# Projections of attention B: two buffers of normalised and turned rows, a PSUM tile of its own for v, and q and k turned and split one side at a time

**Trace summary.** How to read it: one execution, slowest core, us unless ns; L and a number is a source line. 1 busy time by engine, 2 the same in 40 slices (tenths; PEclk the granted TensorE clock), 3 DMA queues, 4 the chain that set the end, 5 groups by cost and what they waited for, 6 DMA issues and landing times. The chain is left out here.

```text
span 3037.6 us, 29733 instructions; the slowest of 8 cores (3015.2 to 3037.6 us)
## 1 busy us (share of the span) xinstructions
PE 2216.8 (73%) x10468; PEld 792.5 (26%) x10468; DVE 2534.5 (83%) x3509; ACT 2367.1 (78%) x2101; POOL 911.3 (30%) x524
## 2 busy tenths in 40 slices
PE   5599999989545786676866767667676686676856
PEld 3122222254221222222222222222222222222213
DVE  3788887066558999999999999999999999999943
ACT  1077776500127899999999999999999999999991
POOL 0022222100010153362542624426244262452600
PEclk8589987699765898898988989889888898888987
DMA  2100000100120000000000000000000000000001
GB/s 66 27 12 17 17 18 12 32 0 1 36 63 21 11 1 11 11 1 11 2 9 11 1 11 9 2 11 1 11 11 1 11 1 11 11 1 1 1 0 40
DMA packets 28115, 39.69 MB, mean 13 GB/s; under 512 B 5824, under 2 KB 22976, under 8 KB 27968
## 3 DMA queue, kind: packets, MB, share of 16 engines
q1 hardware_dynamic: 27968, 37.79, 4.8%
HBM read 27.62 MB, written 9.96 MB: 12 GB/s over the span
## 5 line engine op out<-in xcount | busy, mean ns | idle before, releaser
L1427 POOL TENSOR_TENSOR ab_f<-ab_f 128x3072 f32<-128x3072 f32 (+2 forms) x150 | 794.7, 5307 | 1183.0 <-DVE ab_neg L1351 1183.0
L1280 PE MATMUL ab_psX<-ab_f,ab_per_right 128*128 128x512 f32 x768 | 433.6, 647 | 301.3 <-ACT ab_f L1457 301.1
L1345 DVE TENSOR_SCALAR ab_f<-ab_psC 128x1024 f32<-128x1024 f32 (+1 forms) x614 | 597.6, 1033 | 49.4 <-PE ab_psC L1251 26.3
L1361 DVE TENSOR_TENSOR ab_f<-ab_psC,ab_f 128x1024 f32<-128x1024 f32 (+1 forms) x615 | 590.7, 1033 | 5.5 <-PE ab_psC L1255 3.7
L1251 PE MATMUL ab_psC<-ab_qs,ab_ks 97*128 97x512 bf16 (+1 forms) x1024 | 393.1, 422 | 168.0 <-DVE ab_f L1345 93.9
L1466 ACT ACTIVATE ab_f<-ab_f 128x2048 f32<-128x2048 f32 x256 | 492.0, 1922 | 1.0
L1251 PE MATMUL ab_psC<-X 97*128 97x512 bf16 (+1 forms) x1024 | 380.2, 407 | 118.9 <-DVE ab_f L1345 85.0
L1443 ACT ACTIVATE ab_f<-ab_f 128x4096 f32<-128x4096 f32 x128 | 454.8, 3608 | 3.2 <-POOL ab_f L1427 2.3
L1475 ACT ACTIVATE ab_f<-ab_f 128x4096 f32<-128x4096 f32 x128 | 450.9, 3603 | 1.8 <-DVE ab_f L1361 1.6
L1255 PE MATMUL ab_psC<-ab_neg,ab_two 128*128 128x512 fp8e4 x1024 | 410.0, 400 | 0.0
L546 ACT ACTIVATE aa_pt<-aa_ps 128x512 f32<-128x512 f32 (+3 forms) x640 | 302.6, 546 | 126.3 <-PE aa_ps L573 124.3
(11 more groups left out here) (183 smaller groups left out, 2001.1 us busy)
## 6 DMA issues: line engine op xcount, KB each, us to landing
f_ew<-in_expert_w SPq DMA_DIRECT2D x4, 1024.0 KB
aa_q<-parts_a_q SPq DMA_DIRECT2D x32, 96.0 KB
aa_k<-parts_a_k SPq DMA_DIRECT2D x32, 96.0 KB
parts_b_q<-pb_part SPq DMA_DIRECT2D x24, 128.0 KB
parts_b_k<-pb_part SPq DMA_DIRECT2D x24, 128.0 KB
X<-in_x SPq DMA_DIRECT2D x4, 512.0 KB, 7.7
parts_a_q<-pa_part SPq DMA_DIRECT2D x24, 64.0 KB, 1.9
parts_a_k<-pa_part SPq DMA_DIRECT2D x24, 64.0 KB, 1.9
```

Of the source, the lines that this page charges most:

```text
L1280: nc.tensor.matmul(psX[k % 2][:], per_right[:], f[:, i, c:c + BANK], start=True, stop=False)
L1345: last = nc.vector.tensor_scalar(place_of(n)[:, a:b, :], cosine, CLIP, -CLIP, ALU.min, ALU.max)
L1361: last = nc.vector.tensor_tensor(place_of(n)[:, a:b, :], numerator, place_of(n)[:, a:b, :], ALU.mult)
L1427: nc.gpsimd.tensor_tensor(cols, cols, cols, ALU.mult).then_inc(squared, 1)
```

**Timings so far.**

| | before |
|---|---|
| time, median of 3 runs (us) | 3053.57 (3031.39 to 3102.31) |
| the profiled execution's own time (us) | 3039.31 |
| its span (us), of the slowest core | 3037.6 |
| VectorE busy, share of the span | 2534.5 us, 83% |
| ScalarE busy | 2367.1 us, 78% |
| TensorE matmul busy | 2216.8 us, 73% |
| GpSimd busy | 911.3 us, 30% |
| the stage, 782 to 873 us: PE, DVE, ACT, POOL busy (us) | 65.38, 52.33, 23.59, 8.39 |
| its tail and the next stage's start, 873 to 925 us | 5.06, 18.46, 4.75, 8.11 |

**Computes.**

```python
x = x + attn_a(layernorm(x), ...)          # (2, 2048, 256), 16 heads
x = x + ffn(layernorm(x), ...)             # 8 experts, the best one
x = x + attn_b(layernorm(x), ...)          # the stage changed lies at its head
x = x + ffn(layernorm(x), ...)

def attn_b(x, w_qkv, b_qkv, w_out, b_out):
    q, k, v = split(x @ w_qkv.T + b_qkv, 3)      # each 256 wide, 16 heads of 16
    q, k = q / max(|q|, 1e-12), k / max(|k|, 1e-12)   # per head
    cos = q @ k.T                                # per head, 2048 x 2048
    score = (1 + arccos(clip(cos))) ** -3.2
    ...                                          # normalise by row and column sums
    return probs @ v @ w_out.T + b_out
```

**Patch.**

`xn` and `xnT` get two buffers each, `psV` a tile of its own, and `psR` shrinks to one side (q or k), two banks. The unit q and k are turned, split and stored a side at a time. The orders on TensorE, ScalarE and VectorE are written out anew; the arithmetic stays. The diff is cut to tiles, orders and the waits that changed; `project_qk`, `take_qk`, `squares`, `root`, `copy_turned`, `sum_squares`, `inverse_norms` and `unit_vectors` hold the instructions of before.

```diff
-                xn = sb("pb_xn", [P, CH, C], ctx=ctx)
-                xnT = sb("pb_xnT", [P, KC, CW], ctx=ctx)
+                xn = [sb(f"pb_xn{i}", [P, CH, C], ctx=ctx) for i in range(2)]
+                xnT = [sb(f"pb_xnT{i}", [P, KC, CW], ctx=ctx) for i in range(2)]
...
-                psR = ps("pb_psR", [P, HB, CW], ctx=ctx)
-                psV = psT[:].rearrange("p k (t n) -> p (k t) n", n=C)
+                psR = ps("pb_psR", [P, HB // 2, CW], ctx=ctx)
+                psV = ps("pb_psV", [P, CH, C], ctx=ctx)
...
+                def side(s):
+                    return slice(s * HB // 2, (s + 1) * HB // 2)
...
                         for n in range(NCH):
                             for i, made in enumerate((high, mid, low)):
-                                sp.wait_ge(made, n + 1)
-                                for blk in range(HB):
+                                for s in range(2):
+                                    sp.wait_ge(made, 2 * n + s + 1)
+                                    for blk in range(s * HB // 2, (s + 1) * HB // 2):
...
+                        def high_part(m, s):
+                            act.wait_ge(unit_turned, 2 * m + s + 1)
+                            act.wait_ge(stored, m * (n_stores * 16))
+                            nc.scalar.activation(part[0][:, side(s), :], psR[:], ACT.Copy).then_inc(high, 1)
+
+                        def mid_part(m, s):
+                            act.wait_ge(rested, 2 * m + s + 1)
+                            nc.scalar.activation(part[1][:, side(s), :], rest[:, side(s), :], ACT.Copy).then_inc(mid, 1)
...
+                        copy_turned(0)
+                        for n in range(NCH + 1):
+                            m = n - 1
+                            if m >= 0:
+                                root(m)
+                                high_part(m, 0)
+                            if n + 1 < NCH:
+                                copy_turned(n + 1)
+                            if m >= 0:
+                                mid_part(m, 0)
+                            if n < NCH:
+                                squares(n)
+                            if m >= 0:
+                                high_part(m, 1)
+                                mid_part(m, 1)
...
+                                pool.wait_ge(mid, 2 * n + s + 1)
+                                nc.gpsimd.tensor_tensor(part[2][:, side(s), :], rest[:, side(s), :], part[1][:, side(s), :],
+                                                        ALU.subtract).then_inc(low, 1)
...
+                        def turn(n):
+                            pe.wait_ge(xnT_ready, n)
...
+                        def project_v(n, t):
+                            if n > 0:
+                                pe.wait_ge(v_taken, (n - 1) * CH + 2 * (t // 2) + 2)
...
+                        def turn_units(m, s):
+                            pe.wait_ge(unit_ready, m + 1)
+                            if 2 * m + s > 0:
+                                pe.wait_ge(rested, 2 * m + s)
...
+                        turn(0)
+                        for n in range(NCH):
+                            pe.wait_ge(xnT_ready, n + 1)
+                            for t in range(3):
+                                project_qk(n, t)
+                            if n > 0:
+                                turn_units(n - 1, 0)
+                            project_qk(n, 3)
+                            if n + 1 < NCH:
+                                turn(n + 1)
+                            project_v(n, 0)
+                            project_v(n, 1)
+                            if n > 0:
+                                turn_units(n - 1, 1)
+                            project_v(n, 2)
+                            project_v(n, 3)
+                        for s in range(2):
+                            turn_units(NCH - 1, s)
...
+                        normalise(0)
+                        dve.wait_ge(w_in, 32)
+                        for n in range(NCH + 1):
+                            m = n - 1
+                            if m >= 0:
+                                sum_squares(m)
+                            if n < NCH:
+                                if n >= 2:
+                                    dve.wait_ge(unit_turned, 2 * (n - 1))
+                                take_qk(n, 0)
+                            if m >= 0:
+                                inverse_norms(m)
+                            if n < NCH:
+                                take_qk(n, 1)
+                            if m >= 0:
+                                unit_vectors(m)
+                            if n < NCH:
+                                take_qk(n, 2)
+                                if n + 1 < NCH:
+                                    normalise(n + 1)
+                                take_qk(n, 3)
+                            if m >= 0:
+                                take_rest(m, 0)
+                            if n < NCH:
+                                take_v(n, 0)
+                                take_v(n, 1)
+                            if m >= 0:
+                                take_rest(m, 1)
+                            if n < NCH:
+                                take_v(n, 2)
+                                take_v(n, 3)
```

More of the change, by code:

```diff
@@ L977, in project_b_stage @@
                 unit_ready, unit_turned = sem("unit_ready"), sem("unit_turned")
-                high, rested, mid, rested2, low, stored = (sem(x) for x in ("high", "rested", "mid", "rested2", "low", "stored"))
+                high, rested, mid, low, stored = (sem(x) for x in ("high", "rested", "mid", "low", "stored"))
                 n_stores = 3 * HB
-                def batches(eng, beside):
-                    for c in range(NCH + 1):
-                        beside(c if c < NCH else None, c - 1 if c > 0 else None)
+                def side(s):
+                    return slice(s * HB // 2, (s + 1) * HB // 2)
                 with nc.Block() as block:
@@ L992, in _ @@
                             for i, made in enumerate((high, mid, low)):
-                                sp.wait_ge(made, n + 1)
-                                for blk in range(HB):
-                                    side, heads = "qk"[blk // 2], (blk % 2) * (H // 2)
-                                    dst = parts_b[side][heads:heads + H // 2, i, :, ds(n * CW, CW)]
-                                    sp.dma_start(dst, part[i][:, blk, :]).then_inc(stored, 16)
+                                for s in range(2):
+                                    sp.wait_ge(made, 2 * n + s + 1)
+                                    for blk in range(s * HB // 2, (s + 1) * HB // 2):
+                                        heads = (blk % 2) * (H // 2)
+                                        dst = parts_b["qk"[s]][heads:heads + H // 2, i, :, ds(n * CW, CW)]
+                                        sp.dma_start(dst, part[i][:, blk, :]).then_inc(stored, 16)
                         sp.wait_ge(stored, NCH * n_stores * 16)
@@ L1003, in _ @@
                     def _(act):
[L1004 to L1029, removed]
@@ L1031, in _, with copy_turned, root @@
-                        batches(act, beside)
+                        def copy_turned(n):
+                            act.wait_ge(turned, n + 1)
+                            nc.scalar.activation(xnT[n % 2][:], psT[:], ACT.Copy).then_inc(xnT_ready, 1)
+                        def root(m):
+                            act.wait_ge(summed, m + 1)
+                            nc.scalar.activation(norm[:], norm[:], ACT.Sqrt).then_inc(rooted, 1)
+                        def high_part(m, s):
+                            act.wait_ge(unit_turned, 2 * m + s + 1)
+                            act.wait_ge(stored, m * (n_stores * 16))
+                            nc.scalar.activation(part[0][:, side(s), :], psR[:], ACT.Copy).then_inc(high, 1)
@@ new lines, in mid_part, with squares @@
+                        def mid_part(m, s):
+                            act.wait_ge(rested, 2 * m + s + 1)
+                            nc.scalar.activation(part[1][:, side(s), :], rest[:, side(s), :], ACT.Copy).then_inc(mid, 1)
+                        def squares(n):
+                            act.wait_ge(qk_taken, n * CH + CH)
+                            act.wait_ge(summed, n)
+                            nc.scalar.activation(square[:], qk[n % 2][:], ACT.Square).then_inc(squared, 1)
+                        copy_turned(0)
@@ L1033, in _ @@
                     @block.gpsimd
                     def _(pool):
-                        for n in range(0, NCH):
-                            pool.wait_ge(mid, n + 1)
-                            nc.gpsimd.tensor_tensor(part[2][:], rest[:], part[1][:], ALU.subtract).then_inc(low, 1)
+                        for n in range(NCH):
[3 more added lines that the diff above has]
+                                                        ALU.subtract).then_inc(low, 1)
@@ L1043, in _ @@
```

(70 more changed lines are left out.)

**Outcome.** Change in run time: -0.58%.

The kernel after is a little faster: the ratio of its runs to those of before is 0.9942, 95% interval 0.9914 to 0.997, which is 17.6 us of 3033.63. The medians of all twenty runs on either side, 3033.64 and 3033.63 us, are no measure of it, since they hold runs in which a die ran at a lower clock; the ratio leaves those out.

A forecast was written before the change was run, and what follows sets the result against it. No engine is full in the projection stage; its ring waits until VectorE has taken v. Savings of 5.3 us in each of two chunks, 1.5, 0.5 and 3.5 make about 16 us: 3036 us, between 3012 and 3056.

The forecast's parts named there:

- within 2%: Whole kernel: time changes by no more than 2% either way, given chance 0.97; faster by more 0.02, slower by more 0.01.
- the credit given to the buffers and the bank: B's projection stage: two buffers and v's own bank let turning and copying fit beside v, some 8 us off a chunk.
- The clock: TensorE in the projection stage: may fall to its lower clock in new gaps, part of the about 3058 us case.
- the new one at 18 us: Projection stage: time between first projections of successive chunks falls from 23.5 to about 18 us, after part comes back.
- the two periods with the collision: Projection stage, two chunks whose normalisation lies under GpSimd's subtraction: 5.3 us saved in each.
- The period before them: Projection stage, the chunk before those two, where GpSimd had been idle: some 1.5 us saved.
- the start: Start of the projection stage: 0.5 us saved.
- From the last first projection to the end: Stage's tail: halves overlap, about half the 4.05 us subtraction and two store issues leave, some 3.5 us saved.
- The other way out: Projection stage: one turned bank stalls each side, TensorE's clock falls, extra steps add 5 us, about 3058 us; no separate chance.

**Why the prediction was right in its sum, and where it was wrong.**

The change made the kernel 0.6% faster, ratio 0.9942 (0.9914 to 0.997), or 17.6 us. The forecast was 16 us, half a per cent, and "within 2%"; the stage of the projections shrank from 118.0 to 100.7 us on the mean of the cores, so nothing outside it is needed to explain the time. The median of the runs after, 3033.64 us, lay in the range of 3012 to 3056 us. That it lies so near to the forecast of 3036 is luck: the forecast was counted down from 3053.57, the median of the first three runs before, and the median of twenty was 3033.63.

**The main cause is that the normalisation no longer waits behind GpSimd's subtraction, nor TensorE behind the normalisation.** With the subtraction of the kernel before merely held back until the tiles were normalised, the four tiles took 1.4 instead of 5.1 us and the stage 108.5 us, 9.5 less. With the normalisation moved between the takes of q and k, and one buffer and one shared tile as before, the stage took 105.7 us on the mean and 103.5 on the six cores whose matmuls ran undisturbed: 12 to 15 of the 17.3 us. The page SBUF — State Buffer of the Trainium skill, section "Who interferes with whom", says that an elementwise step of VectorE with a scalar can need the port pair that it shares with GpSimd, and that the one that issues second is then blocked until the first is done, while a reduction never contends; by that rule a tile of the normalisation that comes behind the subtraction's start waits out its 4.2 us. The trace agrees: the four tiles took 5.11 us under the subtraction and 1.37 without it, and a sum of squares 2.27 to 2.28 us either way.

**The step that failed is the credit given to the buffers and the bank.** The prediction said that two buffers and a tile of its own for v take some 8 us off a chunk, because turning and copying then fit beside v; it saw the normalisation under the subtraction, but gave that no term of its own. With the normalisation moved, TensorE kept busy in the gaps, and v still in the shared tile, the three periods (a period runs from one chunk's sum of squares to the next) were together 52.6 us, against 52.9 in the full change and 51.8 on its three cores with the clock at 1.00 throughout. With one buffer of normalised rows in the full change, its later periods stayed at 17.28. The tile of its own matters in the new order of VectorE, which takes the first q and k ahead of the inverse norms: with v put back into the shared tile there, the periods rose to 19.5, 22.3 and 22.1 us and the stage to 110.2. So the tile is needed for the order that was built, but the order of before reached nearly the same periods without it.

**The clock was priced on the wrong side.** The prediction had it as a danger in the new gaps. In fact TensorE's granted clock was 0.79 to 0.80 in the periods before, where the gaps around the turn dropped it; after, it was 1.00 in the second and third period on every core, and in the first 1.00 on three cores and 0.91 on five. The first two projections of a chunk fell from 6.3 and 6.5 to 3.6 us. With spare transposes in the gaps of the kernel before and nothing else changed, the periods lost 1.5, 2.0 and 2.2 us, so the clock is a second cause, smaller than the first; the two overlap, because with a shorter gap the clock came back on most cores without spare work. The Trainium skill's page TensorE: Matmul & The Clock Gate, section "HAM oscillation — how this bites in real kernels", tells of a loop whose waits let the clock fall in every turn of the loop, and that in a loop rebuilt so that the array stays warm a second PSUM buffer brought no further gain. The 52.6 against 52.9 us agree with that for the order of before; in the new order the second tile brought 9.5 us.

**The other terms.** The prediction counted a period from one first projection of q and k to the next, and put the new one at 18 us. By that count, on the mean of the cores, the two periods with the collision fell from 23.20 and 23.54 us to 16.76 and 17.27: 6.4 and 6.3 us where 5.3 each was forecast. The period before them fell from 18.06 to 13.76, 4.3 us where 1.5 was forecast, and the start gave 0.7 where 0.5 was. From the last first projection to the end nothing was gained (43.90 and 44.29 us), where 3.5 was forecast. A chunk's turn now stands ahead of the v projections of the chunk before, so its first projection comes sooner; part of what the periods gain by this count is therefore missing at the end. Counted from the last sum of squares, the end itself gave 2.8 us, since the second side waits for the one turned bank, 2.73 us on core 7; that end took 27.2 to 27.4 us in every experiment that left the sides whole and 24.6 in those that kept them apart, so these 2.8 us, about a sixth of the gain, belong to the sides. The sum of 16 us came nearer to the 17.3 than its terms did, and that is in part luck.

**The other way out** was that the one turned bank stalls each side and the ring stays at 23.5 us. It did not happen: in the second period of core 7 the second side's turn (848.61 us) stands between two pairs of v projections without a wait before it, and the low parts fall on steps of VectorE that are not held up (a sum of squares beside one took 2.28 us, as without).

**What to carry to other kernels.**

When a short step on VectorE shows several times its usual duration, look first for what GpSimd does in that window: holding GpSimd back by one wait gave 9.5 of the 17.3 us here, and moving the step 12.4. Before giving a bank to a ring, try its order alone; and where the granted clock falls in a gap of TensorE, count the gap twice, as the wait and as the slower matmuls behind it. A change inside a stage of 4% is better read from that stage on every core than from the kernel's time, whose spread is larger than the whole gain.

**What was not expected of the hardware.**

The collision moves rather than goes: in the kernel before, with the normalisation out of the way, GpSimd's subtraction stretched the 128x128 maximum of the inverse norms from 0.23 to 1.81 us. The kernel before shows it once by itself, 1.61 us in the last chunk, which has no normalisation ahead of it.

And the length of a gap does not settle the clock. With the normalisation moved, TensorE was idle for 1.51 us ahead of each turn on every core. Over the second period the granted clock was 1.00 on cores 2, 3 and 7, 0.91 on core 0 and 0.82 on cores 1 and 6. The kernel after waits 2.06 us before each first side's turn: behind the first of these waits the clock fell on five cores and held on three, and in the second and third period it was 1.00 on all eight. What decides it was not tried.
